# Attention values without padding, reciprocals widened by GpSimd, two copies joined, and ten heads summed by VectorE

### What is the reference?

```python
x = x + tanh(g_xattn) * attention(layernorm(x), ctx, fside, mask)   # 16 heads of 8
#   logits = q @ k.T / sqrt(8) + (1 - mask) * -1e9
#   attn = softmax(logits) * fside
#   out = (attn @ v) @ wo + bo
x = x + tanh(g_ffn) * experts(layernorm(x))                         # 32 experts of 64, top 4
```

### Which lines change?

- The values' weights and biases lose their zeros: products of 64 columns in place of 256, and two additions of 64 rows put the heads into their strips of `vmain`, whose other columns are set to zero once. The array of weights loaded at the start is 832 columns wide, not 1,408.
- The reciprocals are widened on GpSimd, behind `mask16`.
- `ct` goes away: the turned `wrem`, `xn` and `rexp` lie side by side in `wT`, and one copy of 512 columns brings them.
- ScalarE takes the sums of heads 0 to 5 alone; VectorE sums heads 6 to 15.
- One step of the first group's gates, and a load in the last steps of the attention loop, come earlier.

```diff
@@ -37,6 +37,7 @@
 HALF = H // 2
+SUMMED = 6
 EXPERTS, FE, TOP = 32, 64, 4
@@ -68,7 +69,8 @@
 W0_COLS = 3 * P + 4 + 4
-W1_COLS = 4 * HALF * STRIP // 2 + HALF * STRIP + 5 * P
+VCOLS = HALF * DH
+W1_COLS = 3 * VCOLS + 5 * P
@@ -148,7 +149,8 @@
         wmain, wrem = sb("wmain", [P, HALF // 2, P]), sb("wrem", [P, 2, P])
-        wT = sb("wT", [P, 2, 10, P])
+        wT = sb("wT", [P, 2, 12, P])
+        xnT, rexpT = wT[:, :, 10, :], wT[:, :, 11, :]
         rexp = sb("rexp", [P, H, DH])
@@ -274,10 +276,12 @@
-            def reload(k, p, slot, with_ctx=True):
+            def reload(k, p, slot, with_ctx=True, chunk=None):
                 load_mask(k + 2, p)
+                if chunk is not None:
+                    widen(0, 0, chunk)
                 sp.wait_ge(w_ready, k + 1)
@@ -339,9 +343,7 @@
                     keep(0, 0)
-                reload(k, k % 2, k % RING4, with_ctx=k < B - RING4)
-                if k > OUT:
-                    widen(0, 0, k - OUT - 1)
+                reload(k, k % 2, k % RING4, with_ctx=k < B - RING4, chunk=k - OUT - 1 if k > OUT else None)
             widen(0, 0, BLOCKS // CUT - 1)
@@ -409,7 +411,7 @@
                         rows = slice(KMAIN * e, KMAIN * e + KMAIN)
-                        last = pe.matmul(ps[rows, bank_v, 0:HALF * STRIP], ctxT[:, slot, KREM:KREM + KMAIN], wv_st[:, e, :], start=True, stop=True)
+                        last = pe.matmul(ps[rows, bank_v, 0:VCOLS], ctxT[:, slot, KREM:KREM + KMAIN], wv_main[:, e, :], start=True, stop=True)
                     last.then_inc(v_done, 1)
@@ -670,8 +672,11 @@
                     for h in range(4 * r, 4 * r + 4):
-                        v = act.activation(soft[:, p, h * KEYS:(h + 1) * KEYS], ps[:, bank_lg[r], (h - 4 * r) * KEYS:(h - 4 * r + 1) * KEYS],
-                                           ACT.Exp, bias=negmax[:, p, h:h + 1], accum_out=sums[:, p, h:h + 1])
+                        o, i = soft[:, p, h * KEYS:(h + 1) * KEYS], ps[:, bank_lg[r], (h - 4 * r) * KEYS:(h - 4 * r + 1) * KEYS]
+                        if h < SUMMED:
+                            v = act.activation(o, i, ACT.Exp, bias=negmax[:, p, h:h + 1], accum_out=sums[:, p, h:h + 1])
+                        else:
+                            v = act.activation(o, i, ACT.Exp, bias=negmax[:, p, h:h + 1])
                     return v
@@ -695,21 +700,17 @@
                     act.wait_ge(ct_done, t + 3)
-                if batch(t - 2):
-                    after(act, oT_ready, t - 3)
-                    act.copy(wT[:, p, 8:10, :].rearrange("p c k -> p (c k)"), ps[:, bank_c, 0:2 * P])
                 if batch(t + 2) or batch(t - 2):
+                    if batch(t - 2):
+                        after(act, oT_ready, t - 3)
                     after(act, qk_done, min(t + 1, B) if isinstance(t, int) else t + 1)
-                    cols = slice(0 if batch(t + 2) else P, 2 * P if batch(t - 2) else P)
-                    act.copy(ct[:, p, cols], ps[:, bank_c, 2 * P + cols.start:2 * P + cols.stop]).then_inc(ct_copied, 1)
+                    cols = slice(0 if batch(t - 2) else 2, 4 if batch(t - 2) else 3)
+                    act.copy(wT[:, p, 8 + cols.start:8 + cols.stop, :].rearrange("p c k -> p (c k)"),
+                             ps[:, bank_c, cols.start * P:cols.stop * P]).then_inc(ct_copied, 1)
                 if batch(t):
                     exponentials(0)
-                if batch(t - 1):
-                    act.wait_ge(rsum_ready, t)
-                    after(act, ct_done, t + 3)
-                    act.copy(rexp[:], rsum[:, q, :, None].broadcast_to([P, H, DH])).then_inc(rexp_ready, 1)
                 first_group(t)
@@ -948,7 +950,7 @@
                     dve.wait_ge(exp_done[1], t)
-                    dve.tensor_reduce(sums[:, q, HALF:H], heads_of(soft[:, q, HALF * KEYS:H * KEYS]), AX.X, ALU.add).then_inc(sumb_ready, 1)
+                    dve.tensor_reduce(sums[:, q, SUMMED:H], heads_of(soft[:, q, SUMMED * KEYS:H * KEYS]), AX.X, ALU.add).then_inc(sumb_ready, 1)
                 if isinstance(t, int) and t == SHARE:
@@ -999,7 +1001,14 @@
                     after(dve, pv_done, t - 1)
-                    dve.tensor_tensor(vmain[:, q, :], ps[:, bank_v, 0:HALF * STRIP], bv_st[:], ALU.add).then_inc(vmain_ready, 1)
+                    if isinstance(t, int) and t == 1:
+                        dve.wait_ge(zeroed, 2)
+                    spots = lambda v: v.rearrange("p (g h d) -> p g h d", h=2, d=DH)
+                    for e in range(2):
+                        rows = slice(KMAIN * e, KMAIN * e + KMAIN)
+                        v = dve.tensor_tensor(free_dims(vmain[rows, q, DH * e:DH * e + 1], (2 * STRIP, HALF // 2), (STRIP + 2 * DH, 2), (1, DH)),
+                                              spots(ps[rows, bank_v, 0:VCOLS]), spots(bv_main[rows, :]), ALU.add)
+                    v.then_inc(vmain_ready, 1)
                     after(dve, vrem_ready, t - 2)
@@ -1007,7 +1016,7 @@
                     after(dve, r_done, t - 2)
-                    dve.tensor_tensor(oT[:], ps[:, bank_v, HALF * STRIP + P:HALF * STRIP + 2 * P], ct[:, p, P:2 * P],
+                    dve.tensor_tensor(oT[:], ps[:, bank_v, HALF * STRIP + P:HALF * STRIP + 2 * P], rexpT[:, p, :],
                                       ALU.mult).then_inc(oT_ready, 1)
@@ -1221,15 +1230,15 @@
                     gates(0)
+                if t == GATED + 1:
+                    gates_top(0)
                 if t == GATED + 2:
-                    gates_top(0)
+                    gates_against(0)
                 if t == GATED + 3:
-                    gates_against(0)
+                    gates_more(0)
                 if t == GATED + 4:
-                    gates_more(0)
+                    gates_rank(0)
                 if t == GATED + 5:
-                    gates_rank(0)
-                if t == GATED + 6:
                     gates_kept(0)
@@ -1297,6 +1307,11 @@
                                        ALU.add, ALU.mult).then_inc(mask16_ready, 1)
+                if batch(t - 1):
+                    pool.wait_ge(rsum_ready, t)
+                    after(pool, ct_done, t + 3)
+                    pool.tensor_tensor(rexp[:], rsum[:, q, :, None].broadcast_to([P, H, DH]), ones[:].rearrange("p (h d) -> p h d", d=DH),
+                                       ALU.mult).then_inc(rexp_ready, 1)
                 if batch(t - 2):
```

More of the change, by code:

```diff
@@ L96, in build @@
         bias_q, bias_k, gates_in, headmask = (w0[:, 3 * P + f:3 * P + l] for f, l in ((0, 1), (1, 2), (2, 4), (4, 8)))
-        wv_st = w1[:, 0:2 * HALF * STRIP].rearrange("p (e c) -> p e c", e=2)
-        bv_st = w1[:, 2 * HALF * STRIP:3 * HALF * STRIP]
-        wv_sb, wo_sb, remmask, bv_rows, bo_rows = (w1[:, 3 * HALF * STRIP + k * P:3 * HALF * STRIP + (k + 1) * P] for k in range(5))
+        wv_main = w1[:, 0:2 * VCOLS].rearrange("p (e c) -> p e c", e=2)
+        bv_main = w1[:, 2 * VCOLS:3 * VCOLS]
+        wv_sb, wo_sb, remmask, bv_rows, bo_rows = (w1[:, 3 * VCOLS + k * P:3 * VCOLS + (k + 1) * P] for k in range(5))
         eyes = sb("eyes", [P, 4 * (KMAIN + KREM)], F16)
@@ L137, in build @@
         xn = sb("xn", [P, 2, D])
-        ct = sb("ct", [P, 2, 2 * P])
         qT = sb("qT", [P, 2, P])
@@ L398, in project_qk @@
                     o = ps[:, bank_d, :]
-                    pe.matmul(o[:, 0:P], wq_sb[:], ct[:, up, 0:P], start=True, stop=True)
+                    pe.matmul(o[:, 0:P], wq_sb[:], xnT[:, up, :], start=True, stop=True)
                     pe.matmul(o[:, P:P + KWIDE], wk_sb[:], ctxT[:, slot, 0:KWIDE], start=True, stop=True).then_inc(qk_done, 1)
@@ L830, in _ @@
             dve.memset(ones[:], 1.0).then_inc(ones_ready, 1)
+            dve.memset(vmain[:], 0.0).then_inc(zeroed, 1)
             def token_stats(first, last):
@@ L1262, in _ @@
             pool.wait_ge(zeroed, 1)
+            pool.wait_ge(ones_ready, 1)
             pool.wait_ge(first_w, 16)
@@ L1463 @@
     wv_heads, bv_heads = (inputs[n].reshape(-1, H, DH) for n in ("L0_xattn_wv_k", "L0_xattn_wv_b"))
-    wv_strips = np.zeros((D, 2, HALF, 4, DH), np.float32)
-    bv_strips = np.zeros((2, HALF, 4, DH), np.float32)
-    for m in range(HALF):
-        for e in range(2):
-            wv_strips[:, e, m, 2 * (m % 2) + e] = wv_heads[:, 2 * m + e]
-            bv_strips[e, m, 2 * (m % 2) + e] = bv_heads[0, 2 * m + e]
+    wv_even_odd = np.concatenate([wv_heads[:, e::2].reshape(D, VCOLS) for e in range(2)], axis=1)
+    bv_even_odd = np.concatenate([np.tile(bv_heads[:, e::2].reshape(1, VCOLS), (KMAIN, 1)) for e in range(2)])
     headmask, remmask, restart, eyes = shape_constants()
@@ L1474 @@
                   column("L0_xattn_wk_b"), rows("g_xattn"), rows("g_ffn"), headmask]
-    attn_cols = [wv_strips.reshape(D, 2 * HALF * STRIP), np.repeat(bv_strips.reshape(2, HALF * STRIP), KMAIN, axis=0),
+    attn_cols = [wv_even_odd, bv_even_odd,
                  inputs["L0_xattn_wv_k"], inputs["L0_xattn_wo_k"], remmask, rows("L0_xattn_wv_b"), rows("L0_xattn_wo_b")]
```

### What does the profiler show before the change?

One profiled execution on the slowest core, in us unless ns is written; L12 is line 12 of the kernel. 1 busy time (PEld: TensorE's weight loads), 2 busy tenths in 40 slices (PEclk: granted clock), 3 DMA queues, 4 the chain that ended last, 5 costly groups with the idle time before them and its releaser, 6 DMA issues.

```text
span 728.3 us, 21832 instructions
## 1 busy us (share of the span) xinstructions
PE 696.3 (96%) x5988; PEld 427.9 (59%) x5988; DVE 600.7 (82%) x1547; ACT 539.1 (74%) x1923; POOL 590.3 (81%) x881
## 2 busy tenths in 40 slices
PE   6898999999899999998899999999999999999997
PEld 4666777776677776776654444444444444444443
DVE  7999999998899999998878889876677776677653
ACT  5698999999899999999946555555555555655553
POOL 2668988889988988987768887887888888888885
PEclk8899999999999999999999999999999999999999
DMA  9422222222222222226607888988888988888983
GB/s 346 160 63 52 69 67 73 58 73 58 61 69 65 68 66 60 68 78 167 153 3 164 189 201 191 241 207 197 201 200 196 241 207 186 202 200 205 232 204 89
DMA packets 69704, 102.44 MB, mean 141 GB/s; under 512 B 16897, under 2 KB 52097, under 8 KB 69121
## 3 DMA queue, kind: packets, MB, share of 16 engines
q1 hardware_dynamic: 68624, 96.99, 55.0%
q10 hardware_dynamic: 1008, 4.59, 1.6%
HBM read 96.31 MB, written 5.24 MB: 139 GB/s over the span
## 4 chain that ended last, share of the span: by engine, by line
PE 58%; ACT 19%; DVE 9%; issue 7%; POOL 3%; DMA 3%; ACTq 1%; SPq 0%; POOLq 0%; DVEq 0%
ACT soft L673 11%; PE ps L572 7%; PE ps L574 7%; PE ps L573 7%; PE ps L588 7%; PE ps L590 7%; PE ps L589 7%; ACT xn L686 2%; DMA mask_in<-in_mask 2%; PE ps L456 2%; PE ps L379 2%; PE ps L435 1%; DVE negmax L976 1%; ACT qT L694 1%; ACT kT L691 1%
## 5 line engine op out<-in xcount | busy, mean ns | idle before, releaser
L1324 POOL TENSOR_TENSOR hid_lo<-hid,hid_hi 128x512 f16<-128x512 f32 x256 | 293.0, 1160 | 59.6 <-ACT hid_hi L772 48.1
L772 ACT CAST hid_hi<-hid 128x512 f16<-128x512 f32 x256 | 156.6, 617 | 152.1 <-DVE hid L1117 151.9
L1117 DVE SCALAR_TENSOR_TENSOR hid<-ps,gates_wide 128x512 f32<-128x512 f32 x256 | 175.9, 688 | 90.3 <-PE ps L574 64.6
L673 ACT ACTIVATE soft<-ps,negmax 128x77 f32<-128x77 f32 x512 | 170.2, 410 | 15.7 <-DVE negmax L959 15.5
L673 ACT ACTIVATION_READ_ACCUMULATOR soft<-ps,negmax 128x1 f32 x512 | 139.5, 290 | 0.0
L1273 POOL TENSOR_TENSOR wmain<-soft,prob_g 128x512 f32<-128x512 f32 x64 | 76.1, 1189 | 36.9 <-ACT soft L673 35.3
L572 PE MATMUL ps<-x_hi,keys_hi 128*128 128x512 f16 x256 | 97.0, 379 | 0.9 <-DVE x_all L971 0.9
L588 PE MATMUL ps<-hid_hi,values_hi 128*128 128x512 f16 x256 | 97.0, 379 | 0.2 <-POOL hid_lo L1324 0.2
L589 PE MATMUL ps<-hid_hi,values_lo 128*128 128x512 f16 x256 | 97.0, 379 | 0.0
L590 PE MATMUL ps<-hid_lo,values_hi 128*128 128x512 f16 x256 | 97.0, 379 | 0.0
L574 PE MATMUL ps<-x_hi,keys_lo 128*128 128x512 f16 x256 | 97.0, 379 | 0.0
(11 more groups left out here) (188 smaller groups left out, 1525.4 us busy)
## 6 DMA issues: line engine op xcount, KB each, us to landing
gates_wide<-gates_dram SPq DMA_DIRECT2D x256, 256.0 KB, 7.2
mask_in<-in_mask SPq DMA_DIRECT2D x64, 128.0 KB, 2.2
ctxT<-in_ctx SPq DMA_DIRECT2D x64, 102.5 KB, 2.0
probT<-in_fsideT SPq DMA_DIRECT2D x64, 64.0 KB, 2.0
out<-keys_raw SPq DMA_DIRECT2D x16, 256.0 KB, 7.9
prob_g<-in_fside SPq DMA_DIRECT2D x64, 38.5 KB, 1.8
x_all<-in_x SPq DMA_DIRECT2D x1, 1280.0 KB, 15.7
keys_raw<-in_keys ACTq DMA_DIRECT2D x1, 1024.0 KB, 11.0
```

What stands on the lines that cost most here:

```text
L673: v = act.activation(soft[:, p, h * KEYS:(h + 1) * KEYS], ps[:, bank_lg[r], (h - 4 * r) * KEYS:(h - 4 * r + 1) * KEYS], ACT.Exp, bias=negm ...
L772: act.copy(hid_hi[:, f % RING, :], hid[:, f % LAG, :]).then_inc(hhi_ready, 1)
L1117: dve.scalar_tensor_tensor(hid[:, f % LAG, :], ps[:, bank_u[f % UP], :], 0.0, gates_wide[:, f, :], ALU.max, ALU.mult).then_inc(hid_ready, 1)
L1324: pool.tensor_tensor(hid_lo[:, f % RING, :], hid[:, f % LAG, :], hid_hi[:, f % RING, :], ALU.subtract).then_inc(hlo_ready, 1)
```

### What were the times without the change?

| what | value |
|---|---|
| median of three runs | 729.42 us (728.91 to 729.5) |
| profiled execution: time, span | 730.08 us, 728.3 us |
| busy: PE, VectorE, ScalarE, GpSimd | 696.3, 600.7, 539.1, 590.3 us |
| busy in 150 to 250 us of the span: PE, VectorE, ScalarE, GpSimd | 96.57, 91.50, 97.10, 88.34 of 100 us |
| granted TensorE clock in that stretch | 1.00 |
| one step near 205 us: line 412, values' products | 0.65 us |
| the same: lines 700 and 704, ScalarE's two copies of 256 columns | 0.47 and 0.49 us |
| the same: line 712, widened reciprocals by ScalarE | 0.44 us |
| the same: line 1302, GpSimd's addition of 128 columns | 0.47 us |
| line 673, mean of one: exponential of a head, read of its sum | 410 ns, 290 ns |
| line 951, mean of one: sums of eight heads | 784 ns |

### Did it help?

Change in run time: +0.46%.

The change made the kernel slower: 733.05 us (median of five runs, 732.05 to 734.21) against 729.5 us, a ratio of 1.0046 with a 95% interval of 1.0033 to 1.0058. The profiled execution took 732.05 us, the fastest of the five, with a span of 730.3 us; that of before took 730.08 us with 728.3.

What follows compares the result with a forecast made beforehand. The prediction took VectorE to close the attention loop's steady steps and TensorE to bound the expert stage, which stays. Sum: 729.4 - 5 + 1.5, about 726 us; predicted 726.0 us, range 721.0 to 730.5 us.

Steps and rivals of the forecast that it cites:

- a gain of 5 us in some 36 late steps: Steady steps of the attention loop: each gains about 0.14 us net, over some 36 steps 5 us.
- a loss of 1.5 us in the first 28: First 28 attention steps, where statistics fill VectorE: longer sums cost 0.04 to 0.1 us a step, 1.5 us in all.
- the shadow of the wide exponential: Steady attention steps: the two smaller value additions on VectorE lie behind line 718 and give nothing there.
- The 0.30 us of waiting for the logits: VectorE between sums and first maximum: waits about 0.30 us for TensorE's logits in a 5.16 us period; this goes.
- the 0.14 forecast: Net gain per steady attention step, about 0.14 us: the 0.30 us wait goes, longer sums cost 0.16.
- the engine that closes the loop: Steady attention steps: VectorE was read as closing the loop, waiting about 0.30 us in a period of 5.16 us.
- idle time seen in one steady step: GpSimd in the attention loop: takes the widening, about 0.46 us, into idle time of 0.67 and 0.34 us.
- the strongest way to slower that I named: Steps with extra GpSimd work: GpSimd closes the loop, 0.1 us on 40 steps gives 733 us; chance of slower 0.15.

### Why was the prediction wrong?

The prediction was 726 us, with a gain of 5 us in some 36 late steps and a loss of 1.5 us in the first 28. The kernel became slower by 0.46%. In the profiled executions the steps from 28 on did win 5.0 us in sum, but by luck: 4.1 us of it came from an order of loads that had no term in the forecast. The early steps lost 6.6 us in place of 1.5.

**The main cause.** VectorE, which had little time to spare, got about 0.31 us more work per step, and in the early steps, which hold row statistics too, a step then lasts as long as VectorE's work. Steps 12 to 27, with two row statistics each, went from 5.16 to 5.34 us. Of the 0.31 us the two additional heads in the sums are 0.16 (0.85 against 0.69 us) and the two value additions of 64 rows 0.15 (0.48 us against 0.33 for one addition of four times the columns). With eight heads summed by VectorE the kernel took 726.98 us, less than before the change; with the two additions placed on the same rows, so that they overlap, 726.32 us, though that kernel leaves out part of the values. The steps fell to 5.18 and 5.12 us in these runs. With the one wide addition back they fell to 5.18 us too, but that kernel's wider products cost as much in the late steps (732.87 us).

**The step that failed: in the first 28 steps the value additions had no term.** I put two small additions into the shadow of the wide exponential, worth nothing, and for the early steps priced the longer sums alone. The shadow is there in the late steps: with both additions on rows 0 to 63, which takes 0.22 us from VectorE, steps 34 to 43 stayed at 4.96 us. In the early steps the row statistics fill it, and what the additions take longer shows in full. They take longer because the second works on rows 64 to 127 and the next instruction on all rows again, and in both places VectorE starts an instruction only when the one before has ended. After the change the two took 0.45 us and the next began 0.04 us later; with both on rows 0 to 63 it began 0.26 us after the first, before they had ended. The Trainium skill, page "VectorE: DVE Perf Modes", section "Two Vector instructions with no wait between them", has a rule for this: an instruction whose operands start in another group of 32 rows than those before it is held, and "a held instruction starts only when every earlier Vector instruction has finished." The two runs agree with it, 0.48 against 0.26 us.

**The loss of the early steps was put at 0.04 to 0.1 us a step.** It was 0.18 in steps 12 to 27 and 0.32 in steps 3 to 5, where five statistics fill the time behind the exponential and nothing can hide. The profile before had said so: in 120 to 170 us of its span VectorE, the third engine in this line, was busy 49.56 of 50 us, though ScalarE, the fourth, set the pace there with 50.00.

```profile
120.00:170.00 50.00, 50.00 (x612) 37.77 (x612) 49.56 (x148) 50.00 (x232) 41.63 (x82) 1.00 0.26 67
```

VectorE's room in a step was 5.16 less 5.03, about 0.13 us, if 0.31 is taken from the 5.34 us that it fills now. All in all step 2 to step 27 lost 6.6 us instead of 1.5; some 1.4 us of that, in steps 8 to 16, came back when ScalarE did the widening and so belong to GpSimd.

**The steady steps came near the forecast, in part by luck.** The 0.30 us of waiting for the logits went, the sums took 0.16 of it, and steps 34 to 43 fell from 5.16 to 4.96 us, a little more than the 0.14 forecast. But I had read VectorE as the engine that closes the loop, and the trace before speaks for ScalarE: in 220 to 250 us it was busy 30.00 of 30 us, no wait of it is listed, and the chain of work that ended last runs over ScalarE alone there. TensorE, the first busy time in the line below, was busy all the time too, but that chain does not touch it. The late logits were then an effect of its pace, and they came earlier because ScalarE was relieved. No run changes ScalarE's work alone in the kernel before, so this is read from the trace.

```profile
220.00:250.00 30.00, 30.00 (x379) 22.39 (x379) 27.98 (x76) 30.00 (x142) 26.33 (x53) 1.00 0.27 69
```

VectorE also waited a second time in each such step, which I passed over. The instruction below is the last before the sums; after the change the sums start 0.20 us behind it (224.56 and 224.76). Before, they could so have started at 207.35, but they waited for the wide exponential until 207.57.

```profile
207.15 0.28 DVE L1010 TENSOR_TENSOR oT<-ps,ct 128x128 f32<-128x128 f32 x1
```

So VectorE's own work was 5.16 - 0.30 - 0.22 = 4.64 us; with 0.16 for the sums and 0.15 for the additions that makes 4.95, and 4.96 was measured. The 0.22 us that I missed and the 0.15 us that I put at nothing nearly cancel. Such steps are also fewer than 36: where the first group's gates are ranked VectorE has more to do, and steps 44 to 52 lost 2.0 us (52.91 against 50.93). With eight heads summed by VectorE they took 50.71 us. The diff also ranks these gates one step earlier; that, and the joined copy, were not run alone.

**GpSimd had no room in the steps that matter.** I let the widening pass into idle time seen in one steady step; of its two waits the longer comes in each step from 205 to 240 us of the span before, the one of 0.34 us for the mask in one of these seven steps. In the steps in which GpSimd also finishes the row statistics or normalizes rows it is full, and it makes TensorE wait for `vrem`: 5.4 us in 40 to 210 us of the span, against 2.0 us before the change and 1.5 us with the widening back on ScalarE. That kernel took 728.41 us, 4.6 less, with all regular steps unchanged. So the strongest way to slower that I named, GpSimd, is real, but as a second cost: in the regular steps it sets nothing. That this way was priced at 733 us and 733.05 was measured is a coincidence, as the sum there held nothing for VectorE.

**A gain that I did not price.** Issuing the mask before the gates' loads in the last steps was part of the diff, and I gave it no term. With the old order put back alone the kernel took 738.86 us, 5.8 us more, of which 4.9 lie in steps 58 to 63, where GpSimd waits for the mask behind 512 KB of gates; without the new order the change would have been slower by 1.2%.

**Why undoing more does not win more.** With both the sums and the widening back on ScalarE the time was 726.99 us, no better than with the sums alone: ScalarE is then full, 30.00 of 30 us, at 5.10 us a step. With the values padded again TensorE is full, 29.93 of 30 us, at 5.12 us a step, which takes back what VectorE wins in the early steps (732.87 us). In these late steps the four engines lie within some 0.2 us of one another (28.95 to 29.73 of 30 us busy after the change), and a piece of work moved from one is paid by the next.

### What carries over to other kernels?

When several engines are nearly full, read the room of the receiving engine in each kind of step, above all in those with extra work, not in the one steady step where it waits. Cutting an operation in two to save its columns is no saving by itself: look at whether the pieces start on the same rows and can overlap. Price every line of a diff, the order of loads included.

### What did the hardware show that was not expected?

Two additions of 64 columns on rows 0 to 63 and 64 to 127 hold VectorE for 0.48 us, one addition of 256 columns on all rows for 0.33, and two of 64 columns on the same rows for 0.26. So a quarter of the columns took longer, and the price is in moving between row groups, 0.22 us for going to rows 64 to 127 and back. It was paid in full in steps without a wait on VectorE (5.34 against 5.12 us) and not at all where VectorE would have waited for the exponential (4.96 us in both).
